# x2 of the last half in two halves, its rank rows in three float32r products, and other waits on VectorE and TensorE

### What is the reference?

```python
# x: [32 batches, 32 tokens, 128]
x = x + zX * lap_x(x) + zY * lap_y(x) + zR * x * (1 - x)           # "x1"; zX, zY, zR per batch
x = x + einsum('bnh,boh->bno', x, weight[subject]) + bias[subject]  # "x2": a matrix for each batch

# x3: a two-layer network with low-rank additions, common ones and one of 8 experts per batch
def with_lora(v, w, common_a, common_b, Wa, Wb):
    low = einsum('bsd,brd->bsr', v, Wa[expert])                     # rank rows, 16 per expert
    return v @ w.T + 2 * (v @ common_a.T) @ common_b.T + 2 * einsum('bsr,bor->bso', low, Wb[expert])
hidden = relu(with_lora(x, wi, common_wi_a, common_wi_b, experts_wi_a, experts_wi_b))    # 512 wide
x = x + with_lora(hidden, wo, common_wo_a, common_wo_b, experts_wo_a, experts_wo_b)

# the last stage
scores = tanh(x @ W1 + b1) @ v
p = softmax(where(mask_by_type, scores, -1e30))
x = x + (p @ x) / count
```

### What was edited?

The rank matrix is split into `a1h` (ScalarE, after the first half's relus) and `a1l` (GpSimd, after its bias sums). In the last half, VectorE adds x2 in two instructions of 256 columns, ScalarE rounds it in two, and VectorE picks `mid` of the first step before it splits x2 instead of after its counts; `pick_low(2)` follows directly. On TensorE the last products to the output come ahead of the rank rows; these are three float32r products, interleaved with the three of block 0, and the step that adds `mid` to the output (`up(0)`) moves from behind block 1 to before it. `up` of the later steps goes by groups of 128 columns. VectorE loses waits that another wait or an earlier one stands for; TensorE waits for split weights in each function that reads them, where it waited once ahead of them all.

```diff
@@ -297 @@
             pool.wait_ge(s["along_ready"], 3)
             subtract_growth(2)
             add_bias(2)
+            pool.wait_ge(s["a1h_ready"], 1)
+            pool.tensor_tensor(a1l[:], win[:, W_IN["a"]], f32(a1h[:]), ALU.subtract).then_inc(s["a1l_ready"], 1)
 
             pool.wait_ge(s["type_ready"], 2)
             pool.wait_ge(s["d_pool"], 16)
...
@@ -332 @@
                 act.copy(y[:, gs], PS_ROWS[i][:, 0:P * PARTS[i][1]].rearrange("p (g d) -> p g d", d=D))\
                     .then_inc(s["rows_ready"], 1)
 
-            def split_x2(i):
-                act.wait_ge(s["x2_ready"], i + 1)
-                act.copy(x2h[:, tokens(i)], x2[:, tokens(i)]).then_inc(s["x2h_ready"], 1)
+            def split_x2(h):
+
+                ts = slice(T + T // 2 * h, T + T // 2 * (h + 1))
+                act.wait_ge(s["x2_ready"], 3 + h)
+                act.copy(x2h[:, ts], x2[:, ts]).then_inc(s["x2h_ready"], 1)
 
             def split_wi(h):
                 cols = slice(F // 2 * h, F // 2 * (h + 1))
...
@@ -409 @@
             gather(24, 32)
             for k in range(K):
                 relu(0, k)
+            act.copy(a1h[:], win[:, W_IN["a"]]).then_inc(s["a1h_ready"], 1)
             copy_rows(2)
-            split_x2(2)
+            split_x2(0)
+            split_x2(1)
             split_low(2)
             relu(1, 0)
             relu(1, 1)
...
@@ -456 @@
 
             def add_up(i):
                 bs = batches(i)
-                dve.wait_ge(s["along_ready"], i + 1)
-                dve.wait_ge(s["across_ready"], i + 1)
+                dve.wait_ge(s["across_ready" if i < 2 else "along_ready"], i + 1)
                 dve.tensor_tensor(sums[:, bs], along[:, bs], across[:, bs], ALU.add).then_inc(s["sums_ready"], 1)
 
             def react_to(i):
...
@@ -468 @@
 
             def add_x1(i):
                 bs = batches(i)
-                dve.wait_ge(s["sums_ready"], i + 1)
                 dve.wait_ge(s["react_ready"], i + 1)
                 dve.tensor_tensor(x1[:, bs], sums[:, bs], react[:, bs], ALU.add).then_inc(s["x1_ready"], 1)
 
...
@@ -478 @@
                 bs, xs = slice(2 * BU + n, 3 * BU + n), x[2][:, n:n + BU]
                 if not h:
                     dve.wait_ge(s["along_ready"], 3)
-                    dve.wait_ge(s["across_ready"], 3)
                 dve.tensor_tensor(sums[:, bs], along[:, bs], across[:, bs], ALU.add).then_inc(s["sums_ready"], 1)
                 if not h:
                     dve.wait_ge(s["rest_ready"], 3)
                 dve.scalar_tensor_tensor(out=react[:, bs], in0=rest[:, bs], scalar=1.0, in1=xs, op0=ALU.add,
                                          op1=ALU.mult).then_inc(s["react_ready"], 1)
-                dve.wait_ge(s["sums_ready"], 3 + h)
                 dve.wait_ge(s["react_ready"], 3 + h)
                 dve.tensor_tensor(x1[:, bs], sums[:, bs], react[:, bs], ALU.add).then_inc(s["x1_ready"], 1)
 
...
@@ -503 @@
 
             def add_x2(i):
 
-                if i == 2:
+                dve.tensor_tensor(by_batch(x2[:, tokens(i)]), by_batch(PS_Y[i][:, 0:P * PARTS[i][1]]), x1b[:, batches(i)],
+                                  ALU.add).then_inc(s["x2_ready"], 1)
+
+            def add_last_x2(h):
+
+                w = T // 2
+                ts, bs = slice(T + w * h, T + w * (h + 1)), slice(BU * (2 + h), BU * (3 + h))
+                if not h:
                     dve.wait_ge(s["y_done"], 3)
                     dve.wait_ge(s["x1b_ready"], 3)
-                dve.tensor_tensor(by_batch(x2[:, tokens(i)]), by_batch(PS_Y[i][:, 0:P * PARTS[i][1]]), x1b[:, batches(i)],
-                                  ALU.add).then_inc(s["x2_ready"], 1)
+                dve.tensor_tensor(by_batch(x2[:, ts]), by_batch(PS_Y[2][:, w * h:w * (h + 1)]), x1b[:, bs], ALU.add)\
+                    .then_inc(s["x2_ready"], 1)
 
             def split_x2(i):
                 ts = tokens(i)
-                dve.wait_ge(s["x2_ready"], i + 1)
-                dve.wait_ge(s["x2h_ready"], i + 1)
+                dve.wait_ge(s["x2_ready" if i < 2 else "x2h_ready"], i + 1 + (i == 2))
                 dve.tensor_tensor(x2l[:, ts], x2[:, ts], f32(x2h[:, ts]), ALU.subtract).then_inc(s["x2l_ready"], 1)
 
             def split_wi(h):
...
@@ -632 @@
                     .then_inc(s["words_ready"], 1)
             scale_neighbours(0)
             scale_second(0)
+            add_up(0)
             react_to(0)
-            add_up(0)
             add_x1(0)
             dve.tensor_scalar(expert[:], subjects, first_sb[:, FIRST["expert"]], ALPHA, ALU.is_equal,
                               ALU.mult).then_inc(s["expert_ready"], 1)
...
@@ -676 @@
                     .then_inc(s["type_ready"], 1)
             relu_rest(0, 2)
             relu_rest(0, 3)
-            add_x2(2)
+            add_last_x2(0)
+            add_last_x2(1)
+            pick_mid(0)
             split_x2(2)
+            pick_low(2)
 
             count = pin[:, POOL["count"]]
             dve.wait_ge(s["d_pool"], 16)
...
@@ -689 @@
             dve.tensor_tensor(cnt_sum[:], cnt_part[:, 0], cnt_part[:, 1], ALU.add).then_inc(s["cnt_sum_ready"], 1)
             dve.wait_ge(s["cnt_sum_ready"], 1)
             dve.tensor_scalar(cnt[:], cnt_sum[:], count[:, 0:1], None, ALU.add).then_inc(s["cnt_ready"], 1)
-            pick_mid(0)
-            pick_low(2)
             split_low(2)
             add_x3(0)
             relu_rest(1, 0)
...
@@ -792 @@
 
                 return PS_HID[K * c + k][:, cols], wih[:, ks], wil[:, ks], x2h[:, ts], x2l[:, ts], cols.start == 0, False
 
+            def high_down():
+
+                pe.wait_ge(s["a1h_ready"], 1)
+                pe.wait_ge(s["a1l_ready"], 1)
+                pe.wait_ge(s["x2h_ready"], 4)
+                high(PS_LOW[1][:], a1h[:], a1l[:], x2h[:, T:2 * T], x2l[:, T:2 * T], True, False)
+
+            def low_down():
+                pe.wait_ge(s["x2l_ready"], 3)
+                pe.matmul(PS_LOW[1][:], a1h[:], x2l[:, T:2 * T], start=False, stop=True).then_inc(s["low_done"], 1)
+
+            def high_block():
+
+                pe.wait_ge(s["x2h_ready"], 4)
+                high(*base(2, 0))
+
+            def low_block():
+                pe.wait_ge(s["x2l_ready"], 3)
+                o, wh, _, _, vl, _, _ = base(2, 0)
+                pe.matmul(o, wh, vl, start=False, stop=False)
+
             def x2_products(i, *ks):
-                pe.wait_ge(s["x2h_ready"], i + 1)
+                pe.wait_ge(s["x2h_ready"], i + 1 + (i == 2))
                 products(*[base(i, k) for k in ks], vl_ready=(s["x2l_ready"], i + 1))
 
             def high_products(i):
...
@@ -827 @@
                 c, cols = here(i)
                 ts = tokens(i)
                 whole = cols.stop == T
+                pe.wait_ge(s["b1h_ready"], 1)
+                pe.wait_ge(s["b1l_ready"], 1)
                 pe.wait_ge(s["lowh_ready"], i + 1)
                 for last in products(*[(PS_HID[K * c + k][:, cols], b1h[:, P * k:P * (k + 1)], b1l[:, P * k:P * (k + 1)],
                                         lowh[:, ts], lowl[:, ts], False, whole) for k in blocks],
...
@@ -850 @@
             def to_mid(n, k):
 
                 c, cols, w = hidden_columns(n)
+                pe.wait_ge(s["a2h_ready"], 1)
+                pe.wait_ge(s["a2l_ready"], 1)
                 pe.wait_ge(s["hh_ready"], K * c + k + 1)
                 ks = slice(P * k, P * (k + 1))
                 (last,) = products((STEPS[n]["mid"][:, 0:w], a2h[:, ks], a2l[:, ks], hh[:, c, k, cols],
...
@@ -870 @@
             def to_out(n, k):
 
                 c, cols, w = hidden_columns(n)
+                pe.wait_ge(s["woh_ready"], 1)
+                pe.wait_ge(s["wol_ready"], 1)
                 pe.wait_ge(s["hh_ready"], K * c + k + 1)
                 ks = slice(P * k, P * (k + 1))
                 products((STEPS[n]["out"][:, 0:w], woh[:, ks], wol[:, ks], hh[:, c, k, cols], hl[:, c, k, cols],
...
@@ -877 @@
 
             def up(n):
                 pe.wait_ge(s["mid_ready"], n + 1)
-                for gs in by_group(STEPS[n]["n"]) if n == 0 else [slice(0, P * STEPS[n]["n"])]:
+                for gs in by_group(STEPS[n]["n"]):
                     last = pe.matmul(STEPS[n]["out"][:, gs], wout[:, W_OUT["b"]], mid[:, step_tokens(STEPS[n])][:, gs],
                                      start=False, stop=gs.stop == P * STEPS[n]["n"])
                 last.then_inc(s["out_done"], 1)
...
@@ -968 @@
             down(1)
             rest_products(1)
             low_products(1)
-            pe.wait_ge(s["b1h_ready"], 1)
-            pe.wait_ge(s["b1l_ready"], 1)
             pe.wait_ge(s["d_late"], 16)
             second_difference(2)
             for k in range(K):
                 whole_lora(k)
-            pe.wait_ge(s["a2h_ready"], 1)
-            pe.wait_ge(s["a2l_ready"], 1)
             high_to_mid(0)
             high_to_mid(1)
             low_to_mid(0)
-            pe.wait_ge(s["woh_ready"], 1)
```

(12 more changed lines are left out.)

### Where does the old version spend its time?

The page is one execution under the profiler, slowest core; times in us unless marked ns, Lnnn a source line. Parts: engine busy times, 40 slices in busy tenths (PEclk is TensorE's granted clock), DMA queues, the critical chain, the costliest instruction groups (busy, mean ns, idle before and its releaser), DMA issues.

```text
span 49.7 us, 1177 instructions
## 1 busy us (share of the span) xinstructions
PE 45.2 (91%) x394; PEld 38.4 (77%) x394; DVE 33.0 (66%) x87; ACT 22.3 (45%) x72; POOL 16.9 (34%) x35
## 2 busy tenths in 40 slices
PE   3999999989999999999999999999999999989500
PEld 4999997868799888865668888768899989759300
DVE  2248999898899799987633985482954460666700
ACT  0910284956799999000404003384592011546400
POOL 5229279922839805303998000000003300040000
PEclk9999999999999999999999999999999999999999
DMA  0396999920000000000000000000000000000191
GB/s 0 102 212 234 374 366 379 398 96 13 0 7 0 0 0 0 0 0 7 7 0 0 0 0 0 0 0 13 0 0 0 0 0 0 0 0 0 49 332 54
DMA packets 1910, 3.28 MB, mean 66 GB/s; under 512 B 224, under 2 KB 1120, under 8 KB 1904
## 3 DMA queue, kind: packets, MB, share of 16 engines
q1 hardware_dynamic: 1616, 2.99, 17.7%
q10 hardware_dynamic: 288, 0.22, 1.3%
HBM read 2.69 MB, written 0.52 MB: 65 GB/s over the span
## 4 chain that ended last, share of the span: by engine, by line
PE 71%; DVE 17%; issue 3%; ACT 2%; DVEq 1%; ACTq 0%
PE bank L723 9%; PE bank L731 9%; PE bank L724 8%; PE bank L736 8%; PE bank L784 5%; PE bank L744 4%; DVE hl L544 4%; PE bank L881 4%; PE bank L928 3%; PE bank L805 3%; PE bank L763 2%; PE bank L953 2%; PE bank L943 2%; PE bank L896 2%; PE bank L812 2%
## 5 line engine op out<-in xcount | busy, mean ns | idle before, releaser
L544 DVE SCALAR_TENSOR_TENSOR hl<-bank,hh 128x512 fp32r<-128x512 f32 x8 | 5.3, 687 | 2.2 <-ACT hh L350 2.2
L265 POOL TENSOR_TENSOR part<-e,rden 128x128 f32<-128x128 f32 (+1 forms) x2 | 0.7, 348 | 15.9 <-DVE rden L604 15.9
L327 ACT COPY wb<-wsub 128x128 f32 x26 | 5.8, 298 | 0.0
L350 ACT ACTIVATE hh<-bank 128x512 fp32r<-128x512 f32 x8 | 4.4, 594 | 3.0 <-PE bank L731 2.9
L736 PE MATMUL bank<-const-float32-0.0 128*128 128x128 f32 x16 | 4.0, 429 | 0.8 <-PEq L1110 0.8
L723 PE MATMUL bank<-hh,a2h 128*128 128x256 f32 (+1 forms) x12 | 4.2, 349 | 0.0
L736 PEld LDWEIGHTS bank<-const-float32-0.0 128*128 128x128 f32 x16 | 3.6, 330 | 0.7 <-issue 0.7
L723 PE MATMUL bank<-hh,woh 128*128 128x256 f32 (+1 forms) x12 | 4.1, 343 | 0.0
L332 ACT COPY y<-bank 128x256 f32<-128x256 f32 (+1 forms) x3 | 1.3, 445 | 5.8 <-PE bank L763 5.8
L731 PE MATMUL bank<-hl,woh 128*128 128x256 f32 (+1 forms) x12 | 3.8, 320 | 0.0
L724 PE MATMUL bank<-hh,a2l 128*128 128x256 f32 (+1 forms) x12 | 3.8, 320 | 0.0
(11 more groups left out here) (123 smaller groups left out, 121.5 us busy)
## 6 DMA issues: line engine op xcount, KB each, us to landing
wout<-w_out SPq DMA_DIRECT2D x1, 576.0 KB, 6.3
wsub<-w_subject SPq DMA_DIRECT2D x1, 512.0 KB, 4.0
win<-w_in SPq DMA_DIRECT2D x1, 320.0 KB, 4.5
bin_<-b_in SPq DMA_DIRECT2D x1, 256.0 KB, 5.1
late_sb<-late SPq DMA_DIRECT2D x1, 256.0 KB, 5.3
out<-res SPq DMA_DIRECT2D x1, 256.0 KB, 2.3
x_sb<-x_next SPq DMA_DIRECT2D x1, 192.0 KB, 3.9
pin<-pool_in SPq DMA_DIRECT2D x1, 146.0 KB, 6.2
```

Of the source, the lines that this page charges most:

```text
L327: act.copy(wb[:, b], wsub[:, bass.ds(at, D)]).then_inc(s["wb_ready"], 1)
L350: act.activation(hh[:, c, k], PS_HID[K * c + k][:], ACT.Relu).then_inc(s["hh_ready"], 1)
L544: dve.scalar_tensor_tensor(out=hl[:, c, k], in0=PS_HID[K * c + k][:], scalar=0.0, in1=f32(hh[:, c, k]), op0=ALU.max, op1=ALU.subtract).the ...
```

### How fast was the old version?

| | |
|---|---|
| median of three runs | 51.72 us |
| the profiled execution | 51.53 us |
| its span in the trace | 49.7 us |
| TensorE busy | 45.2 us (91%) |
| VectorE busy | 33.0 us (66%) |
| ScalarE busy | 22.3 us (45%) |
| GpSimd busy | 16.9 us (34%) |
| the chain that ended last | TensorE 71%, VectorE 17%, issue 3%, ScalarE 2% |
| TensorE clock granted | full in all 40 slices |

### What was predicted before the run?

The prediction took TensorE's chain from 24 us on as the bound. The group around x2 ending 0.5 us earlier, plus at most 0.1 us from VectorE's dropped waits, led to 51.2 us, range 50.8 to 51.7.

### Faster or slower?

Change in run time: -1.4%.

The changed kernel takes 50.95 us, the median of six runs (50.70 to 51.20); six runs of the kernel before gave 51.72 us (51.52 to 51.94). The ratio is 0.986, with a 95% interval from 0.9827 to 0.9894, so 0.55 to 0.89 us are gained. The time forecast was 51.2 us, in a range from 50.8 to 51.7.

What follows compares the result with a forecast made beforehand.

Steps and rivals of the forecast that it cites:

- what bounds the kernel: From 24 us on, the chain of waits runs almost wholly on TensorE; all that follows the x2 group moves with it.
- the rank rows were to be picked later: After x2 of the last half: later picking does no harm, as lora products read these rows only some 2 us afterwards.
- the group around x2: TensorE, last half: output products fill the gap before x2, three products replace 1.16 us; group ends 0.5 us earlier.
- The copy: ScalarE's second half copy of x2, 256 columns: about 0.40 us, ending near 26.82, so TensorE waits hardly at all.
- The 1.16 us that the forecast gave the rank rows: TensorE around x2 of the last half: full-precision rank rows take 1.16 us, replaced by three products, 0.69 us.
- VectorE's dropped waits: Where x1 of the last half is made: 0.02 us each plus a little issue time, at most 0.1 us in all.
- the rival: TensorE's some sixty further waits cost 0.02 us each: 1.2 us lost against 0.5 won, about 52.4 us; slower: chance 0.08.

### Why was the prediction right in its total and off in two terms?

**The main cause.** The change took the kernel from 51.72 to 50.95 us (ratio 0.986) by two savings of like size. With only its work kept (x2's rank rows, the first layer's low-rank products, in float32r; the new order; x2 in halves) the kernel took 51.41 us against 51.79; with only its waits kept it took 51.38 against 51.79. In the traces the first saving is 0.33 us on TensorE around x2 of the last half (5.14 to 4.81 us from the last product to mid, the second layer's rank rows, to the first lora product, the first that reads the picked rank rows of x2), the second 0.21 us a little earlier (2.02 to 1.81 us from the subject rows to the third low product to mid), where TensorE no longer waits for VectorE.

**Right: what bounds the kernel.** The prediction said that from 24 us on TensorE's work is the chain and that all behind it moves with it. The distance from the first lora product to the end was 18.7 us before and 18.6 after, though everything came earlier. One reading on the way was wrong without harm: the rank rows were to be picked later, but VectorE picked them at 28.27 us, and at 29.00 before, since they no longer stand behind its counts.

**Right in direction, too large: the group around x2.** The forecast was 0.5 us and the measurement 0.33. It let TensorE start block 0 (the first products with `x2h`, the rounded x2) at once behind ScalarE's copy and run every product in 0.23 us; the step that failed is this start and the first product. The copy was foreseen well: it ends at 26.69 us in a trace where the group begins 0.12 us earlier than before, so at 26.81 on the forecast's clock, against a forecast of 26.82. But TensorE, free at 26.68, started only at 26.83, 0.14 us behind the end of the copy, and after that pause the next product came 0.31 us later and not 0.23. These 0.14 and 0.08 us are what is missing.

The 1.16 us that the forecast gave the rank rows was also a duration and not a price: from their start to that of the next product it was 27.27 - 26.35 = 0.92 us. Even of this, 0.11 us goes with the pause before it: where the full-precision rows follow without a pause it is 0.81 us, both in the run that had them in the new order and in the run that only moved the output products up. The product behind them then takes 0.31 us instead of 0.23. Three float32r products took 28.07 - 27.37 = 0.70 us in their place, so 0.11 and 0.08 us are saved there and not 0.47; the run with full-precision rank rows in the new order shows it with 0.21 us lost. The other 0.12 of the 0.33 is the order: TensorE stood 0.24 us ahead of the rank rows and lost 0.11 at their start, and now it stands 0.15 us ahead of block 0 and loses 0.08. The Trainium skill, FP8 and Floating Point Precision, TensorE Precision Notes, counts four passes for full float32; the trace comes close, with 0.81 us for 512 columns and 0.08 more at the product behind them, against 0.23 for one float32r product of as many.

**Too small: VectorE's dropped waits.** The forecast gave them at most 0.1 us, from their own 0.02 us and a little issue time. They were worth 0.21 us on TensorE, because a stall of 0.46 us went with them: VectorE stood idle in front of the second of its two instructions that make x1 (the input of x2) for the last half. The stall stood in three traces with the old waits (before, the new work with the old waits, the output products moved alone) and in none of the five without them. With nothing but three waits dropped, two right in front of x1 and one in front of the sums it reads, it was gone, and with x1 put back to its old place in VectorE's program by ten added instructions it did not return. So in these traces the waits bring it, not the place; the time of the run with three waits dropped (ratio 0.996, 0.9911 to 1.0008) does not show a gain by itself. Why the second x1 stalls for 0.46 us while the first, with waits of the same form, loses only some 0.07 (0.52 us from the instruction before it, 0.45 without the waits) stays open, as does which of the three is needed for it. Of VectorE's half microsecond only 0.21 reaches TensorE: the third low product to mid waited for the relu's split that VectorE makes behind x1, and started 0.75 us after the subject rows ahead of it; now it starts 0.58 us after them, with TensorE busy throughout, and TensorE's own work is the limit. That is 0.17 of the 0.21 us; the other 0.04 is these subject rows themselves, which waited for x1 before.

**Right: the rival did not come.** The forecast feared 1.2 us from some sixty added waits of TensorE. With the new waits alone the kernel became faster, and the small products of the later steps still start 0.12 us apart. The price was counted too high as well: in the trace the some sixty waits are 29 instructions more, about two waits to each.

**The total.** Forecast 0.5 us in the group and a little for the waits, shown 0.33 and 0.21: an error too large and one too small nearly cancelled, which is luck. The traces account for 0.54 us, just under the interval of 0.55 to 0.89. The two profiled executions themselves lie only 0.52 us apart (51.53 and 51.01), so these traces cannot show where a further 0.2 us would lie, and that stays open. So does the time of the run that only moved the output products up: 0.19 us less in its trace, and 51.81 against 51.79 us in time.

### What carries over to other kernels?

Price a row of instructions by the distance between starts, not by durations, read it where no pause stands ahead of it, and add the standing start to any product that now waits for something fresh. A wait that another wait already stands for need not be free: look in the chain for idle time behind a queue step, since here dropping three such waits was worth as much to TensorE (0.21 us) as making the rank rows of 512 columns cheaper. And split a composite change on the chip: its two halves here came out at 0.993 and 0.994, and neither had been sized right.

### What did the runs show that was not expected?

A fulfilled second wait in front of one VectorE instruction showed as its own step of 0.02 us, with 0.03 and 0.04 us of issue around it, and in front of the second x1 of the last half with 0.46 us behind it; without it the instruction followed 0.03 to 0.04 us behind the one before. The Trainium skill, Perfetto Trace Analysis, Identifying Dependency Chains, says that instructions that wait for several engines may get EventSemaphore instructions inserted ahead of them for the further conditions; the trace shows such an instruction as the 0.02 us step, gone where the second wait is, and here even though both waits are for VectorE's own results. On TensorE, with some sixty waits more, the distances of 0.23 and 0.12 us between products stayed as they were.

In these traces a pause of TensorE cost more than its length: the full-precision products of 512 columns took 0.91 or 0.92 us to the next start behind a pause (three traces) and 0.81 without one (two traces), and the first float32r product of block 0 took 0.30 or 0.31 us behind a pause and 0.23 where it followed another float32r product.
